# Second attention of a fused kernel rescheduled, its norms applied in other ways, and part of the weight loads issued later

### What does this kernel compute?

```python
x = L0_attn_x                                        # 8 batches x 512 tokens x 128
x = layernorm(x + L0_attn(x))                        # gated linear attention, MLP ("GLA" and "mid")
x = layernorm(x + L0_ffn(x))                         # router, top 2 of 8 experts, shared expert
x = layernorm(x + L1_attn(x))                        # the part rescheduled
x = layernorm(x + L1_ffn(x))                         # the part rescheduled

def L1_attn(x):
    q, k, v = split(x @ w_qkv.T)
    att = softmax(q @ k.T * 128 ** -0.5)             # summed over the keys below
    y = einsum('bqk,bvd->bqd', att, v)               # = sum(att, keys) * sum(v, tokens)
    y = y @ w_fc.T + b_fc
    h = x + y
    return (h - mean(h)) * rsqrt(var(h) + eps) * gamma + beta

def L1_ffn(x):
    return gelu(x @ w1 + b1) @ w2 + b2               # 128 -> 512 -> 128
```

### Which lines change?

Five of the eleven LATE loads are issued at first, and the other six one by one behind the input loads in the GLA loop; the three parts of the fill that stood ahead of the loop go behind its steps. In the second attention the order of each engine's work within a step is new, and buffers c_hhat, c_hg, c_xb, c_xbeta and f_h are doubled. The norms m_out and c_out are applied by `scalar_tensor_tensor` in place of `tensor_scalar`, still on VectorE. The norm f_out is applied by ScalarE, with a small shift made by VectorE, which also makes the shift of c_inner in place of GpSimd. The column sum of x comes from `accum_out` of the copy out of PSUM in place of four matmuls a batch. In the diff the removed bodies of the four att_* functions are left out, since they stand above.

```diff
@@ -188,6 +188,7 @@
         ]
         KEYS = [(wk_raw[:, :], a["L0_attn_Wk"]), (wq_raw[:, :], a["L0_attn_Wq"])]
         VALUES = [(w[:, V, :], a["L0_attn_Wv"]), (w[:, G, :], a["L0_attn_Wg"])]
+        MID_WEIGHTS = 5
         LATE = [
             (up0[:, :], a["L0_attn_W1"]),
             (down0[:, :, :], a["L0_attn_W2"].rearrange("(c h) d -> h c d", c=MLP0)),
@@ -286,6 +287,14 @@
                 i = act.activation(o[:, j, :], x[:, j, :], ACT.Identity, bias=n.shift[:, j:j + 1], scale=n.rstd[:, j:j + 1])
             i.then_inc(n.ready, 1)
 
+        def norm_apply_beside_pool(dve, n, b, o, x):
+
+            dve.wait_ge(n.rstd_ready, at(2 * b + 2))
+            for j in range(TILES):
+                i = dve.scalar_tensor_tensor(out=o[:, j, :], in0=x[:, j, :], scalar=n.moments[:, j, 0:1],
+                                             in1=n.rstd[:, j:j + 1].broadcast_to([P, P]), op0=ALU.subtract, op1=ALU.mult)
+            i.then_inc(n.ready, 1)
+
         def norm_apply(dve, n, b, o, x):
             dve.wait_ge(n.rstd_ready, at(2 * b + 2))
             for j in range(TILES):
@@ -347,15 +356,17 @@
         FILL_PARTS = -(-(EMPTY + E * P) // (FILL * P))
 
         def gla_sync(sp):
-            for n in range(3):
-                fill_rows(sp, n)
             for b in range(B):
                 sp.wait_ge(g_xhat_ready, b + 1)
                 if b + 4 < B:
                     gla_load(sp, b + 4)
                 for n in range(2):
-                    fill_rows(sp, 3 + 2 * b + n)
-            assert FILL_PARTS <= 3 + 2 * B
+                    fill_rows(sp, 2 * b + n)
+                if MID_WEIGHTS + b < len(LATE):
+                    dst, src = LATE[MID_WEIGHTS + b]
+                    sp.dma_start(dst, src).then_inc(late_in, 16)
+            for n in range(2 * B, FILL_PARTS):
+                fill_rows(sp, n)
 
         def fill_rows(sp, n):
             first, count = n * FILL * P, min(FILL * P, EMPTY + E * P - n * FILL * P)
@@ -1110,10 +1121,11 @@
         c_xsum = buf(23)[:, 0:P]
         c_z = [buf(23)[:, (1 + i) * P:(2 + i) * P] for i in range(3)]
         c_h = [mtok(0), mtok(1)]
-        c_hhat, c_hg = mtok(2), mtok(3)
+        c_hhat, c_hg = [mtok(2), tok(4)], [mtok(3), tok(5)]
         c_acc = [mtok(4), mtok(5)]
-        c_xb, c_xbeta = mtok(6), mtok(7)
-        f_h = mbuf(8)
+        c_xb, c_xbeta = [mtok(6), tok(6)], [mtok(7), tok(7)]
+        f_h = [mbuf(8), buf(8)]
+        c_xcol = sb("c_xcol", [P, 2])
         f_up = [[mbuf(9 + MLP1 * r + c) for c in range(MLP1)] for r in range(2)]
         f_acc = [mtok(17), mtok(18)]
         f_res = [mtok(19), mtok(20)]
@@ -1128,7 +1140,6 @@
         c_x_ready = sem("c_x_ready")
         c_q_done = sem("c_q_done")
         c_q_ready = sem("c_q_ready")
-        c_xsum_done = sem("c_xsum_done")
         c_xsum_ready = sem("c_xsum_ready")
         c_z_done = sem("c_z_done")
         c_z_ready = sem("c_z_ready")
@@ -1137,12 +1148,11 @@
         c_score_done = sem("c_score_done")
         c_bias_ready = sem("c_bias_ready")
         c_exp_ready = sem("c_exp_ready")
-        c_rden_ready = sem("c_rden_ready")
         c_att_ready = sem("c_att_ready")
         c_h_ready = sem("c_h_ready")
         c_hg_ready = sem("c_hg_ready")
         c_acc_ready = sem("c_acc_ready")
-        c_inner = Norm("c_inner", on_act=True)
+        c_inner = Norm("c_inner", on_act=True, shift_by_dve=True)
         c_out = Norm("c_out")
         f_turned = sem("f_turned")
         f_h_ready = sem("f_h_ready")
@@ -1150,7 +1160,7 @@
         f_gelu_ready = sem("f_gelu_ready")
         f_down_done = sem("f_down_done")
         f_acc_ready = sem("f_acc_ready")
-        f_out = Norm("f_out")
+        f_out = Norm("f_out", on_act=True, shift_by_dve=True)
         f_stored = [sem(f"f_stored{i}") for i in range(2)]
         ATT_STEPS = range(B + 8)
 
@@ -1169,174 +1179,231 @@
...
+        def att_dve(dve, s):
+            b = s - 3
+            if there(b):
+                dve.wait_ge(c_score_done, 4 * b + 2)
+                dve.tensor_reduce(c_bias[b % 2][:, 2:3], bank[6][:, :], AX.X, ALU.min).then_inc(c_bias_ready, 1)
+                dve.wait_ge(c_score_done, 4 * b + 3)
+                dve.tensor_reduce(c_bias[b % 2][:, 0:1], bank[4][:, :], AX.X, ALU.min).then_inc(c_bias_ready, 1)
+            b = s
+            if there(b):
+                dve.wait_ge(y_loaded[b % 2], 16 * TOP * (b // 2 + 1))
+                dve.tensor_tensor(flat(m_acc[b % 2]), y_in[b % 2][0], base[:, b, :], ALU.add).then_inc(m_part_ready, 1)
+            b = s - 8
+            if there(b):
+                norm_shift(dve, f_out, b)
+            b = s - 3
+            if there(b):
+                dve.wait_ge(c_score_done, 4 * b + 4)
+                dve.tensor_reduce(c_bias[b % 2][:, 3:4], bank[7][:, :], AX.X, ALU.min).then_inc(c_bias_ready, 1)
+            b = s - 4
+            if there(b):
+                dve.wait_ge(c_h_ready, b + 1)
+                norm_moments(dve, c_inner, b, c_h[b % 2])
+            b = s - 5
+            if there(b):
+                dve.wait_ge(c_acc_ready, b + 1)
+                dve.wait_ge(c_out.ready, b)
+                norm_moments(dve, c_out, b, c_acc[b % 2])
+            b = s
+            if there(b):
+                dve.wait_ge(m_part_ready, b + 1)
+                dve.tensor_tensor(flat(m_acc[b % 2]), flat(m_acc[b % 2]), y_in[b % 2][1], ALU.add).then_inc(m_acc_ready, 1)
+            b = s - 3
+            if there(b):
+                dve.wait_ge(c_exp_ready, 4 * b + 4)
+                dve.reciprocal(c_rden[:, :], c_den[b % 2][:, :]).then_inc(c_att_ready, 1)
+            b = s - 1
+            if there(b):
+                norm_apply_beside_pool(dve, m_out, b, rows(b), m_acc[b % 2])
+            b = s - 3
+            if there(b):
+                dve.wait_ge(c_att_ready, 2 * b + 1)
+                dve.tensor_tensor(c_att[:, :], c_den[b % 2][:, :], c_rden[:, :], ALU.mult).then_inc(c_att_ready, 1)
+            b = s - 7
+            if there(b):
+                dve.wait_ge(f_down_done, b + 1)
+                dve.tensor_tensor(f_acc[b % 2], tiles(bank[3]), rows(b), ALU.add).then_inc(f_acc_ready, 1)
+            b = s - 4
+            if there(b):
+                norm_shift(dve, c_inner, b)
+            b = s - 3
+            if there(b):
+                dve.wait_ge(c_att_ready, 2 * b + 2)
+                for j in range(TILES):
+                    i = dve.scalar_tensor_tensor(out=c_h[b % 2][:, j, :], in0=c_z[b % 3][:, :], scalar=c_att[:, j:j + 1],
+                                                 in1=c_xb[b % 2][:, j, :], op0=ALU.mult, op1=ALU.add)
+                i.then_inc(c_h_ready, 1)
+            b = s - 7
+            if there(b):
+                dve.wait_ge(f_acc_ready, b + 1)
+                dve.wait_ge(f_out.ready, b)
+                norm_moments(dve, f_out, b, f_acc[b % 2])
+            b = s - 5
+            if there(b):
+                norm_apply_beside_pool(dve, c_out, b, rows(b), c_acc[b % 2])
+            b = s - 2
+            if there(b):
+                dve.wait_ge(c_score_done, 4 * b + 1)
+                dve.tensor_reduce(c_bias[b % 2][:, 1:2], bank[5][:, :], AX.X, ALU.min).then_inc(c_bias_ready, 1)
+            b = s
+            if there(b):
+                dve.wait_ge(m_acc_ready, b + 1)
+                dve.wait_ge(m_out.ready, b)
+                norm_moments(dve, m_out, b, m_acc[b % 2])
...
+        def att_pool(pool, s):
+            b = s - 3
+            if there(b):
+                pool.wait_ge(c_acc_ready, at(b - 1))
+                pool.tensor_tensor(c_xbeta[b % 2][:, :, :], rows(b), each_tile(beta), ALU.add).then_inc(c_xbeta_ready, 1)
+            b = s - 4
+            if there(b):
+                norm_rstd(pool, c_inner, b)
+            b = s - 5
+            if there(b):
+                norm_rstd(pool, c_out, b)
+            b = s - 7
+            if there(b):
+                norm_rstd(pool, f_out, b)
+            b = s - 1
+            if there(b):
+                pool.wait_ge(m_out.ready, b + 1)
+                pool.wait_ge(c_h_ready, at(b - 1))
+                pool.tensor_tensor(c_xb[b % 2][:, :, :], rows(b), each_tile(bfc), ALU.add).then_inc(c_xb_ready, 1)
+            b = s - 4
+            if there(b):
+                pool.wait_ge(c_inner.ready, b + 1)
+                pool.tensor_tensor(c_hg[b % 2][:, :, :], c_hhat[b % 2][:, :, :], each_tile(gamma), ALU.mult).then_inc(c_hg_ready, 1)
+            b = s
+            if there(b):
+                norm_rstd(pool, m_out, b)
+            b = s - 4
+            if there(b):
+                pool.wait_ge(c_hg_ready, b + 1)
+                pool.tensor_tensor(flat(c_acc[b % 2]), flat(c_hg[b % 2]), flat(c_xbeta[b % 2]), ALU.add).then_inc(c_acc_ready, 1)
...
+        def att_pe(pe, s):
+            b = s - 2
+            if there(b):
+                pe.matmul(bank[4][:, :], c_q[b % 2][:, 0:P], c_x[b % 2][:, :], start=True, stop=True).then_inc(c_score_done, 1)
```

(226 more changed lines are left out.)

### Where does the old version spend its time?

The page is one execution under the profiler, slowest core; times in us unless marked ns, Lnnn a source line. Parts: engine busy times, 40 slices in busy tenths (PEclk is TensorE's granted clock), DMA queues, the critical chain, the costliest instruction groups (busy, mean ns, idle before and its releaser), DMA issues. The chain is left out here.

```text
span 564.5 us, 8409 instructions
## 1 busy us (share of the span) xinstructions
PE 459.6 (81%) x2051; PEld 289.5 (51%) x2051; DVE 390.1 (69%) x1295; ACT 280.7 (50%) x577; POOL 305.0 (54%) x361
## 2 busy tenths in 40 slices
PE   3969999938999998724999999991677699996782
PEld 1424444406866666412676776761443366564452
DVE  4869998938997756540555555551578989998852
ACT  4837666544866751111444444441154568874460
POOL 5154665543458877770365665664116767666520
PEclk9979999965999999975999999997586889999897
DMA  5999821001111111111233233212211110000011
GB/s 133 345 408 414 361 115 39 0 0 38 57 39 44 45 50 43 54 53 49 73 85 81 74 85 83 81 42 76 82 38 38 38 37 1 21 19 19 20 37 38
DMA packets 47574, 47.33 MB, mean 84 GB/s; under 512 B 6659, under 2 KB 43153, under 8 KB 45480
## 3 DMA queue, kind: packets, MB, share of 16 engines
q1 hardware_dynamic: 42440, 38.21, 20.6%
q0 software_dynamic: 4352, 8.53, 4.6%
q10 hardware_dynamic: 736, 0.07, 0.1%
HBM read 18.33 MB, written 28.98 MB: 84 GB/s over the span
## 5 line engine op out<-in xcount | busy, mean ns | idle before, releaser
L984 POOL DMA_INDIRECT y_rows<-work,t_to x72 | 69.9, 971 | 64.7 <-ACT work L1065 30.4
L231 PE MATMUL psum<-work,w 128*128 128x512 f32 x176 | 83.9, 617 | 2.4 <-DVE w L1454 2.1
L872 POOL DMA_INDIRECT x_rows<-R,r_slot x64 | 63.1, 986 | 19.1 <-issue 18.4
L1014 PE MATMUL psum<-experts,work 128*128 x144 | 70.2, 611 | 0.0
L1076 DVE TENSOR_TENSOR work<-psum,work 128x512 f32<-128x512 f32 x36 | 24.9, 692 | 59.7 <-ACT work L1056 58.1
L231 PE MATMUL psum<-mid_work,up 128*128 128x512 f32 x96 | 49.5, 655 | 6.6 <-ACT mid_work L1250 6.2
L231 PEld LDWEIGHTS psum<-work,w 128*128 128x128 f32 x176 | 33.6, 197 | 40.8 <-issue 33.4
L1026 PEld LDWEIGHTS psum<-experts,work 128*128 128x128 f32 x288 | 37.6, 191 | 18.6 <-issue 18.6
L1056 ACT ACTIVATE work<-psum 128x512 f32<-128x512 f32 x36 | 21.5, 598 | 48.1 <-PE psum L1014 45.6
L227 PE MATMUL psum<-ident,R 128*128 128x128 f32 x96 | 15.9, 291 | 30.3 <-DVE R L292 30.3
L1026 PE MATMUL psum<-experts,work 128*128 x288 | 38.1, 275 | 1.7 <-DVE work L1082 1.7
(11 more groups left out here) (247 smaller groups left out, 1089.5 us busy)
## 6 DMA issues: line engine op xcount, KB each, us to landing
x_rows<-fill_row SPq DMA_DIRECT2D x16, 1056.0 KB, 12.6
t_in<-x_rows SPq DMA_DIRECT2D x72, 66.0 KB
work<-y_rows SPq DMA_DIRECT2D x16, 256.0 KB, 3.3
mid_work<-in_L_attn_x_dram SPq DMA_DIRECT2D x10, 256.0 KB, 2.9
experts<-in_L_ffn_w_dram SPq DMA_DIRECT2D x2, 1024.0 KB, 7.4
out_dram<-mid_work SPq DMA_DIRECT2D x8, 256.0 KB, 2.3
work<-in_L_attn_x_dram SPq DMA_DIRECT2D x6, 256.0 KB, 6.9
y_rows<-work,t_to POOLq DMA_INDIRECT x72
```

What stands on the lines that cost most here:

```text
L231: return pe.matmul(o, weight, x, start=start, stop=stop)
L872: pool.indirect_dma_start(x_rows, bass.IndirectOffsetOnAxis(r_slot[:, b, j, n:n + 1], 0), R[:, b, j, :], None, bounds_check=EMPTY + E * P ...
L984: pool.indirect_dma_start(y_rows, bass.IndirectOffsetOnAxis(t_to[k % OUT_RING][:, i:i + 1], 0), t_out[k % OUT_RING][:, i, :], None, bounds ...
L1014: m = pe.matmul(t_gu(k)[:, i, :], t_x[k % X_RING][:, i, :], expert_cols[:, bass.ds(first_col[2 * k + i], 2 * HID)], start=True, stop=True)
```

### What were the times without the change?

| | |
|---|---|
| time, median of 3 runs | 565.57 us (564.5 to 565.95) |
| the profiled execution's own time | 566.25 us |
| span of its trace | 564.5 us |
| mean granted TensorE clock | 0.913 |
| PE busy | 459.6 us (81%) |
| DVE (VectorE) busy | 390.1 us (69%) |
| ACT (ScalarE) busy | 280.7 us (50%) |
| POOL (GpSimd) busy | 305.0 us (54%) |

### What happened to the run time?

Faster: a run takes 5.3% less time than it did.

| | before | after |
|---|---|---|
| time, median | 565.76 us (564.5 to 566.51, 4 runs) | 535.68 us (532.9 to 537.68, 4 runs) |
| span of the trace | 564.5 us | 535.9 us |
| mean granted TensorE clock | 0.913 | 0.923 |

The ratio is 0.9467, with a 95% interval of 0.941 to 0.9524: 30 us faster, of which the interval leaves 3 us open either way. The four times after fall into two pairs, 532.9 and 533.75 us against 537.61 and 537.68 us, and the trace is of the slowest, so a difference of 2 us to this kernel is not resolved.

A forecast was written before the change was run, and what follows sets the result against it. The prediction took VectorE to bound the second attention's steady part, though not the whole section. From 565.6 us it took 17 us there and 4 us in the first section: 544.6 us, given as 545, range 534 to 557 us.

The forecast's parts named there:

- VectorE bounds the second attention: Steady part of the second attention: VectorE sets the time, busy 93.2 of 100 us, against TensorE 82.5 and ScalarE 66.1.
- The excess of c_out and m_out is a conflict with GpSimd: Second attention: norm applications at 915 and 493 ns, against 337 for f_out, are slowed by GpSimd's wide sums beside them.
- The two-operand form does not have the conflict: Second attention: c_out and m_out applied by scalar_tensor_tensor would take 347 ns each, untouched by GpSimd.
- The relief of 19 us: Second attention: VectorE work saved by scalar_tensor_tensor, 16.3 us on c_out and 2.7 us on m_out.
- 17 us in the second attention, of 25 us of relief: Second attention: VectorE is relieved of about 25 us, of which 17 us come out as shorter kernel time.
- the discount of 8 us for TensorE and ScalarE as new limits: Second attention: part of VectorE's 25 us relief is lost, as three engines then stand within some ten per cent.
- 4 us in the first section: First section: issuing weights later removes most of VectorE's one 5.0 us wait for input, giving back about 4 us.
- The rival, a ring of waits that makes each batch longer: Second attention: exp, gelu, minima and scores wait in a circle, 1.5 us more per batch, 573.6 us; chance of slower 0.05.
- the weights still land in time: Before the middle section: the weights issued later still arrive before it starts, so no loss was counted there.

### Why was the prediction right in its time and wrong in one of its mechanisms?

**The main cause.** The new order of the second attention's work, with what came with it (doubled buffers, the shift of c_inner by VectorE, the column sum by accum_out), is what made the kernel faster. With VectorE's norms applied as before (tensor_scalar for m_out and c_out, f_out on VectorE) and only these and the early section changed, the kernel took 540.5 us: 25 of the 30 us. The largest part that was traced to a cause is the end of collisions between VectorE's norms and GpSimd's wide sums: with three quarters of the sums left out in the old order, the kernel before became 13.7 us faster, and the same cut brought the changed kernel only 4.8 us.

From run to run the 30 us divide so: 1.7 us for the later weights, 23.4 us for order, buffers, shift and column sum, 6.9 us for f_out on ScalarE, and 2.1 us the other way for the two-operand form (not resolved). These are differences between neighbouring runs, so they add up by construction and give sizes, not a proof. The 1.7 us were measured in the old order alone, where the ratio is clear of 1 (0.9962 to 0.9986).

**VectorE bounds the second attention: right for the kernel before.** It was busy 93% of the steady part there. Its busy time in the section fell from 134.7 to 107.5 us, and the section became 26.1 us shorter, with its idle time about 40 us in both.

**The excess of c_out and m_out is a conflict with GpSimd: right.** The trace before has four applications that span 3.52 us in place of 1.08 us and end 0.33 us behind GpSimd's last 128x512 sum. With three quarters of those sums left out in the old order, the mean of c_out fell from 915 to 399 ns and the kernel took 551.7 us in place of 565.5.

**The two-operand form does not have the conflict: wrong, and this is the step that failed.** The prediction read it off one row, scalar_tensor_tensor at 347 ns where the attention result c_h is made, and took for a property of the form what was one of its place: in the old order that instruction starts when GpSimd's sums are over (at 495.96 us, the last sum having ended at 495.30 us). The kernel before with only the form changed had c_out at 889 ns and m_out at 503 ns and took 566.8 us, 0.2% more than before; the changed kernel with the old form had them at 427 and 336 ns and took 533.6 us. The relief of 19 us that the prediction gave to the form happened (c_out went from 27.4 to 12.1 us of VectorE's time, m_out from 13.8 to 8.9), but it came with the new order, in which the applications lie in gaps between GpSimd's sums. That the total came near is in this part luck. Had the diff changed the form alone, the same working would have missed by an estimated 14 us: 19 of the 25 us of relief, counted at 17 of 25, are 13 us faster, and 1.2 us slower was measured.

The Trainium skill's page "SBUF — State Buffer", section "SBUF: two separate sides", has the rule that fits: VectorE and GpSimd share a port pair, held by one of them for the whole instruction, and VectorE asks for it in its two-port modes and also with two SBUF inputs against a GpSimd operation that reads SBUF. The traces agree for both forms beside the wide sums, at 915 and 889 ns; by that rule the change of form was never a way out. They do not show it for GpSimd's small instructions: one of 1.01 us on 128x4 began during four applications of the changed kernel, which took 1.11 us as in quiet stretches and ended before it.

**17 us in the second attention, of 25 us of relief: too small, 26.1 us measured.** VectorE's relief itself was sized well (27.2 us less busy). Two things were wrong in this term. The first is what a better order gains besides the collisions, which it put at nothing. With three quarters of the sums left out in both kernels they still differ by 20.9 us, and the move of f_out (6.9) and the early section (1.7) explain 8.6 of that. In the traces, the new order with VectorE's norms applied as before has VectorE busy 13.8 us less and idle 7.9 us less in the section than before; its waits for GpSimd fell from 13.5 to 9.8 us, those for TensorE from 14.2 to 10.7 us. The second is the discount of 8 us for TensorE and ScalarE as new limits. They come to stand level with VectorE, at 92% and 87% busy in the steady part beside its 88%, and a discount shows at the move of f_out, which took 15.4 us from VectorE's busy time and 6.9 us from the kernel; for the change as a whole none shows.

**4 us in the first section: too large, 1.7 us measured.** The 5.0 us wait for the input went away, and VectorE got a new wait of 2.0 us for GpSimd in its place. With the later weights alone the first section ended 2.0 us earlier and the load of expert results began 2.4 us earlier, so nothing was lost in the middle section: that the weights still land in time was right.

**The rival, a ring of waits that makes each batch longer: did not come.** VectorE's idle time in the section did not grow, 40.7 against 39.6 us.

What stays open: the order, the doubled buffers, the shift of c_inner and the column sum by accum_out (which takes away 64 matmuls, 9.1 us of TensorE's busy time) were not tried apart, so how the 12 us or so without collisions divide among them is not known. The granted clock of TensorE is a rival for part of them that no run tests. In the kernel before it was 0.70 from 450 to 460 us, where TensorE was busy 9.8 of the 10 us and VectorE only 7.9; with the new order and VectorE's norms applied as before it was 1.00 from 440 to 460 us.

Whether the two-operand form costs the 2.1 us by which its kernel was slower is not settled either. The runs of the changed kernel themselves lie in two pairs 4 us apart, at a granted clock of 0.923 for the longer pair and 0.930 and 0.927 for the shorter one, which takes as long as the kernel with the old form. In the trace of the changed kernel VectorE is busy 2.0 us more in the section than with the old form, and 1.7 us of it lie in another instruction, the first sum of the expert results (884 ns against 681).

### What carries over to other kernels?

When one operation has very different mean times at different places, look in the timelines at what GpSimd does beside it before giving the difference to the form of the instruction; then cost a new form with a row that stands in the same company. The collisions here showed as busy time of VectorE and in no wait. They are cheaply found by the spread from the shortest to the longest of one instruction (332 to 1428 ns for c_out), and in this kernel they went away when the work was moved to where GpSimd runs no wide sum. Relief given to one engine need not pay in full once others stand level with it: here the last 15 us of it brought 7.

### What did the runs show of the hardware?

The fp32 norm application on 128x128 takes the same time in both forms when no wide sum stands beside it: one instruction has a median of 342 ns as tensor_scalar and 344 ns as scalar_tensor_tensor with a broadcast second operand. The source view of m_out in the kernel before and after, min/median/max in ns:

```profile
L292 DVE TENSOR_SCALAR R<-work,m_out_moments,m_out_rstd x32: 315/342/1419, 398.2 to 489.5; 128x128 f32<-128x128 f32 x32
```

```profile
L294 DVE SCALAR_TENSOR_TENSOR R<-work,m_out_moments,m_out_rstd x32: 316/344/352, 396.5 to 468.0; 128x128 f32<-128x128 f32 x32
```

Beside the sums one c_out instruction took up to 1.43 us as tensor_scalar (kernel before) and up to 1.45 us as scalar_tensor_tensor (kernel after), a little more than one whole sum of 1.27 us. The sums themselves kept their length in the old order (means of 1265 to 1270 ns) and were lengthened a little in the new one (1266 to 1338 ns). Nearly all of the delay fell on VectorE.
